# Queries' exp and key-value take-over placed between the fourth and fifth channel-sum step

### What does this kernel compute?

```python
# first block, eight images of 96 x 56 x 56, image by image ("mix" in the kernel)
x1  = c1(bn(dwconv3x3(c1(bn(x)))))+ x
q, k, v = split(c1(x1, qkv_w))
qp, kp  = exp(0.5*(2q - q*q)), exp(0.5*(2k - k*k))     # per head
kv  = einsum('bhnd,bhne->bhde', kp, v)
z   = 1 / (einsum('bhnd,bhd->bhn', qp, kp.sum(axis=2)) + EPS)
x2  = x1 + c1(einsum('bhnd,bhde->bhne', qp, kv) * z, proj_w)
x3  = x2 + mlp(layernorm(x2))
# start of the second block, still in "mix"
xn  = maximum(layernorm_cf(x3, g1, b1), EPS)
xb  = xn / maximum(xn.sum(axis=1), EPS)                # the channel sums
# then 25 multiplicative updates with a grouped 3x3 convolution ("nnmf"), and an mlp ("tail")
```

### What was edited?

In the turns that have a next image, ScalarE issues the two exps of the queries after the fourth guess of the channel sums (c = 3) and not after the seventh. VectorE issues the two instructions that write `kvm` after the fourth Newton step and not after the seventh. Nothing else is touched: TensorE's order and all waits are as they were.

```diff
                     for c in range(NCH):
                         guess("sum", c, front, "sum_eps", NCH * b + c + 1, sum_log, sum_inv)
-                    if front:
-                        query_exps(b + 1)
+                        if front and c == 3:
+                            query_exps(b + 1)
...
                         newton(chunk(rs, c), bank(front, "sum", c)[0:C, 0:N], C * EPS, yb[:, c % 4, :],
                                tt[:, c % 2, :], sum_t, n).then_inc(sum_z, 1)
-                    if front:
-                        products(b + 1, front)
+                        if front and c == 3:
+                            products(b + 1, front)
                     dve.wait_ge(sum_z, NCH * b + NCH)
```

### What does the profiler show before the change?

The page is one execution under the profiler, slowest core; times in us unless marked ns, Lnnn a source line. Parts: engine busy times, 40 slices in busy tenths (PEclk is TensorE's granted clock), DMA queues, the critical chain, the costliest instruction groups (busy, mean ns, idle before and its releaser), DMA issues. The chain is left out here.

```text
span 5184.8 us, 71572 instructions
## 1 busy us (share of the span) xinstructions
PE 4885.3 (94%) x23730; PEld 2174.8 (42%) x23730; DVE 3657.7 (71%) x4766; ACT 4084.8 (79%) x4972; POOL 2622.7 (51%) x1767
## 2 busy tenths in 40 slices
PE   4998999869999999999999899999999999997799
PEld 2444444424444444444444344444444444443344
DVE  5878888657777777777777677777777777775554
ACT  2666666558888888888888788888888888886565
POOL 0222222236666666666666666666666666664332
PEclk8999999979999999999999999999999999998899
DMA  2111111044444444444444644444444444444331
GB/s 46 46 44 38 38 38 29 20 61 63 75 75 74 74 73 75 75 74 74 74 75 74 96 79 73 75 73 75 75 73 75 73 75 76 73 75 75 93 86 57
DMA packets 2194308, 349.27 MB, mean 67 GB/s; under 512 B 2176288, under 2 KB 2188864, under 8 KB 2188864
## 3 DMA queue, kind: packets, MB, share of 16 engines
q1 hardware_dynamic: 2192448, 329.14, 38.6%
q10 hardware_dynamic: 1792, 19.27, 1.4%
HBM read 50.79 MB, written 40.28 MB: 18 GB/s over the span
## 5 line engine op out<-in xcount | busy, mean ns | idle before, releaser
L1059 POOL TENSOR_TENSOR nu<-x,y 128x870 f32<-128x870 f32 x600 | 1227.2, 2045 | 1317.8 <-ACT y L1015 1283.7
L1123 DVE SCALAR_TENSOR_TENSOR nu<-pr,nu 128x870 f32<-128x870 f32 x600 | 639.9, 1067 | 582.5 <-POOL nu L1059 574.7
L950 PE MATMUL pr<-h,ma 128*64 128x435 f32 x4800 | 1002.2, 533 | 29.8 <-DVE h L850 11.0
L955 PE MATMUL pr<-h,ma 128*64 128x435 f32 x4800 | 996.3, 530 | 0.0
L950 PE MATMUL pu<-nu,mb 128*64 128x392 f32 x4800 | 950.4, 511 | 19.5 <-DVE h L1130 19.3
L955 PE MATMUL pu<-nu,mb 128*64 128x392 f32 x4800 | 948.1, 511 | 0.0
L1130 DVE TENSOR_TENSOR h<-h,pu 128x392 f32<-128x392 f32 x1200 | 618.9, 557 | 406.2 <-PE pu L955 401.1
L1011 ACT ACTIVATE y<-pr,cst 128x870 f32<-128x870 f32 x600 | 588.4, 981 | 336.8 <-PE pr L955 336.7
L1118 DVE SCALAR_TENSOR_TENSOR pr<-pr,y 128x870 f32<-128x870 f32 x600 | 639.9, 1066 | 7.9 <-ACT y L1015 7.9
L1013 ACT ACTIVATE y<-y,cst 128x870 f32<-128x870 f32 x600 | 613.0, 1022 | 19.5
L950 PEld LDWEIGHTS pr<-h,ma 128*64 128x64 f32 x4800 | 363.7, 135 | 553.6 <-issue 483.0
(11 more groups left out here) (163 smaller groups left out, 5087.4 us busy)
## 6 DMA issues: line engine op xcount, KB each, us to landing
h<-h SPq DMA_DIRECT2D x1152, 217.5 KB, 4.8
xb_scratch<-xp SPq DMA_DIRECT2D x8, 1305.0 KB, 6.1
x<-xb_scratch SPq DMA_DIRECT2D x64, 163.1 KB, 7.8
ha_scratch<-hs SPq DMA_DIRECT2D x64, 157.5 KB, 3.4
ha<-ha_scratch SPq DMA_DIRECT2D x8, 1260.0 KB, 12.4
xin<-in_x ACTq DMA_DIRECT2D x8, 1176.0 KB, 7.5
x<-in_x SPq DMA_DIRECT2D x8, 1176.0 KB, 7.3
x_scratch<-x SPq DMA_DIRECT2D x8, 1176.0 KB, 5.6
```

Of the source, the lines that this page charges most:

```text
L950: nc.tensor.matmul(banks[half, i], middle(i)[:, half], moving(i, 0), start=True, stop=True, skip_group_check=True)
L955: ins = nc.tensor.matmul(banks[half, i], sides(i)[:, half], moving(i, 2 * s - 1), start=False, stop=True, skip_group_check=True)
L1059: P.tensor_tensor(nu[:, (b * PAIRS + k) % NUB, :, 0, :], x[:, b, pair(k)], y[:, (b * PAIRS + k) % 2], ALU.mult).then_inc(nu0_ready, 1)
L1123: V.scalar_tensor_tensor(out=v, in0=p, scalar=2.0, in1=v, op0=ALU.subtract, op1=ALU.mult, reverse0=True).then_inc(nu_ready, 1)
```

### What were the times without the change?

| | before |
|---|---|
| median of 3 runs | 5186.21 us (5185.95 to 5186.33) |
| profiled execution, its time | 5186.61 us |
| profiled execution, span | 5184.8 us |
| TensorE matmuls busy | 4885.3 us (94%) |
| VectorE busy | 3657.7 us (71%) |
| ScalarE busy | 4084.8 us (79%) |
| "mix", roughly | the first 1000 us of the span |

### What did the forecast say?

At the seam no engine is full; the chain of ScalarE guesses and VectorE Newton steps ends TensorE's gap. Seven seams of 2.5 us (18 us) plus 1 us of clock, on about 5186 us, gave 5205 us, range 5197 to 5213 us.

### What happened to the run time?

New time over old: 1.0043, so close to no change.

The changed kernel takes 5207.13 us (median of 6 runs, 5203.6 to 5210.37), the kernel before 5185.06 us beside it (6 runs, 5181.68 to 5186.33). The ratio is 1.0043, 95% interval 1.003 to 1.0056: 22 us slower.

What follows compares the result with a forecast made beforehand.

Steps and rivals of the forecast that it cites:

- The main cause: At the image seam: 3.08 us of exps ahead of the fifth guess move the fifth Newton step by about 2.8 us.
- The first release: TensorE's first denominator at the seam: early `kvm` and exps are worth nothing, as it also waits for all seven Newton steps.
- The sizes: Per seam: TensorE's start 2.8 us less roughly 0.3 us of take-over, thus 2.5 us later; VectorE's `xp` 2.6 us later.
- The step that failed: Behind the seam: both engines enter the next image late, nothing absorbs it, and TensorE paces that stage; 7 x 2.5 = 18 us.
- The opposite case of the prediction: At the seam: denominators held by `kvm` and queries alone, TensorE 3.6 us earlier, about 5161 us; faster by over 0.2%: 0.03.
- The clock: At the seams: the longer gap may keep TensorE's clock low a little longer, counted as 1 us in all.

### Why was the prediction right, and where a step of it was not?

**The main cause, as forecast.** At a seam, the passage from one image to the next, ScalarE makes seven guesses of a reciprocal, VectorE improves each by a Newton step, and only then writes `xp`, the divided image. The prediction said that the two exps of the queries, 3.08 us, would stand in front of the fifth guess, that the last three Newton steps would move by 2.8 us, and that this would cost about 2.5 us at each of seven seams, 5205 us in all. Measured were 5207.13 us, 22 us over the kernel before. The exps in the sequence of guesses are the cause: from the first Newton step to the first write of `xp` the kernel before takes 8.69 us and the changed one 11.18 us, at every seam. With the exps moved alone it is 11.42 us and the kernel takes 5203.44 us against 5186.74 us; with the take-over of the key-value matrix (the writes of `kvm`) moved alone it is 8.80 us and 5186.92 us. With only the first exp (1.77 us) ahead of the fifth guess it is 9.89 us, and the kernel takes 5194.52 us against 5184.73 us: the loss follows the length of exp. Seven seams give 17.5, 19.1 and 8.4 us for the changed kernel, the exps alone and the first exp alone; the times are 22.1, 16.7 and 9.8 us longer, and scatter by several us from run to run. At the old place the exps ran on ScalarE beside the last Newton steps of VectorE and held nobody up.

**The first release, as forecast.** The prediction said that an early `kvm` would be worth nothing, since TensorE's first product of the next image, a denominator of the attention, also waits for all seven Newton steps. So it was: in the changed kernel `kvm` is complete 6.0 us before TensorE starts, and TensorE's wait is ended by the seventh Newton step, after 6.44 us. Only one small gain is left: the take-over fell into VectorE's 2.29 us of waiting, which is why both moves together (11.18 us) are 0.24 us a seam better than the exps alone (11.42 us).

**The sizes.** TensorE's start moved by 2.21 us and not 2.5 (gap 4.23 to 6.44 us); the prediction took 0.3 us for the take-over no longer in between, and it was 0.5 us: in the kernel before TensorE began 605.19 - 604.61 = 0.58 us behind the seventh Newton step, in the changed one 616.73 - 616.67 = 0.06 us. VectorE's `xp` moved by 2.50 us, where 2.6 was said. The last Newton steps moved by 2.73 us (the fifth from 4.77 to 7.50 us behind the first), where 2.8 was said: 0.35 us less than the exps are long, mostly because the fifth step had started 0.29 us behind its guess in the kernel before, and starts 0.03 us behind it in the changed one.

**The step that failed: which engine carries the lateness on.** The prediction held that TensorE paces the stage behind the seam; it saw both engines late, but took its 2.5 us a seam from TensorE's late start. The runs showed VectorE in its place. With the changed kernel's first denominators released by five and six Newton steps instead of seven, TensorE started 2.36 us ahead of `xp` after a gap of 4.05 us, and the kernel still took 5208.7 us (5186.74 us for the kernel before beside it). TensorE had to wait up to 3.31 us for a free bank, until VectorE, behind its 6.3 us of `xp`, had made the first attention chunk; in the two turns whose matmuls at the low clock came only at the start, TensorE's first projection came 18.84 and 18.86 us behind `xp`, as before (18.85 us and more); in the others a second slow stretch behind that wait made it 20.5 us or more. The two turns without a second slow stretch took 127.17 and 126.84 us from `xp` to `xp`, against 127.16 and 127.77 us in the changed kernel and 124.96 and 124.46 us in the kernel before. VectorE's first attention chunk starts 7.5 to 7.6 us behind `xp` in all three kernels, whether TensorE starts early or late. It is VectorE's late `xp` that is carried on. The sum came out nearly right although it went by the wrong engine: `xp` starts 2.50 us late, close to the 2.5 us I gave to TensorE, whose own start moved by 2.21 us. Both starts hang on the seventh Newton step, so they moved nearly alike; that the wrong one gave the right sum was luck. The opposite case of the prediction (5161 us, if only `kvm` and the queries held the denominators) took a shorter TensorE gap for a gain, which the 2.36 us of earlier start do not bear out. The full form of it, a first denominator held by no Newton step behind the fourth, was not run.

**The clock.** The prediction gave 1 us in all to TensorE's clock staying low for longer, a term that no row gave it. In the changed kernel the granted clock is 0.50 for the first 6 us of the image, where it was 0.50 for 3 us and 0.84 for the next 3, so the stretch is longer; but from `xp` to the first projection both kernels take the same 19.0 us, because VectorE writes `xp` for most of the slow stretch and its first attention chunk comes only behind that. With nine extra matmuls in the gap the clock stayed at 1.00 over the seam that was read, and the kernel took 5215.96 us, no faster. About 3.6 us of the 21.4 us in the traces lie later in the turn, where single turns of either kernel differ by 1.5 us with the granted clock (0.93 to 0.96). This part of the turn is 96.92 us in the mean before and 97.52 us in the changed kernel; it is 97.27 us with the take-over moved alone, at the same kernel time as before, 97.19 us with the exps alone and 97.24 us with the first exp alone. So at least half of the 3.6 us looks like scatter; how much belongs to the change is left open.

The Trainium skill (Perfetto Trace Analysis, Identifying the Most-Contended Engine) takes the engine with the highest occupancy as the one to improve first. By that TensorE would be the engine here, busy for 94% of the span against 71% for VectorE; at this seam the runs do not agree, as a TensorE gap of 4.05 us in place of 6.44 us brought nothing. The same page of the Trainium skill (Optimization Strategy) asks what each gap is waiting on; asked of the changed kernel's trace, the answer is the seventh Newton step, and asked again once that wait was shortened, it is VectorE's first attention chunk, behind `xp`.

### What carries over to other kernels?

Work that one engine does beside the chain of steps that decides when the next stage starts can be free, and the same work put into that chain is paid for: here the exps held nobody up at their old place, and 1.31 us less exp in the sequence of guesses gave 1.29 us back at a seam. Before an input is made ready earlier, list everything its consumer waits for; the early `kvm` and queries met a consumer that still waited for the last Newton step. And when two engines start late together, let one start early by itself before saying which carries the delay.

### What was not expected of the hardware?

Keeping TensorE's clock up over the seam did not make the kernel faster (5215.96 us, and 5207.13 us without the extra matmuls, with intervals that overlap). With nine extra matmuls in the 6.4 us gap of the changed kernel the granted clock stayed at 1.00 (2.4 GHz), then TensorE ran into a wait of 2.80 us and fell to half (1.2 GHz), in the turn shown about 1.6 us after it took up work again; in another turn the first product behind the same wait already took 1.75 us. Here are three windows of the trace of that kernel, 497 to 506 us (length, then busy times of TensorE, its weight loads, VectorE, ScalarE, GpSimd, then granted clock, DMA share, GB/s):

```profile
497.00:500.00 3.00, 0.55 (x2) 0.00 (x0) 2.93 (x5) 1.67 (x3) 0.00 (x0) 1.00 0.28 93
500.00:503.00 3.00, 2.65 (x6) 1.30 (x7) 2.90 (x6) 0.63 (x1) 0.00 (x0) 0.81 0.95 288
503.00:506.00 3.00, 3.00 (x6) 1.13 (x5) 1.93 (x4) 1.21 (x2) 0.00 (x0) 0.62 0.16 65
```

The clock was still full in the window of the wait and low in the two behind it, in which TensorE was busy for 5.65 of 6 us: the low clock fell on the work behind the pause. The Trainium skill (TensorE: Matmul & The Clock Gate, What's actually happening) describes the low clock as the default state that activity releases, and names 1.2 and 2.4 GHz as the two states; the same product takes 1.70 us or 0.92 us in this trace, close to a factor of two, which agrees. In the changed kernel the slow start of the image happened to fill the time in which VectorE wrote `xp`, so it cost next to nothing.
